# GpSimd's key, value and gamma products behind the turned inverse, and the lower blocks read by ScalarE

## The chip, the cores and the metric

The kernel runs on the eight cores of one Trainium2 chip. Each core computes its own part, half of the 1024 tokens of one of the four batches; no core waits for another. The metric is the device time of the slowest core in microseconds.

## What is computed

Two transformer layers act on tokens of 128 channels. The first has softmax attention (8 heads of 64) and a small gated feed-forward part. The second has a gated delta rule with 4 heads of 32 and a feed-forward part with binarised weights:

```python
def step(state, inp):                       # second layer, for each token
    qt, kt, vt, at, bt, ot = inp
    old   = einsum('bhvk,bhk->bhv', state, kt)
    erase = einsum('bhv,bhk->bhvk', old, kt)
    write = einsum('bhv,bhk->bhvk', vt, kt)
    state = a4 * (state - b4 * erase) + b4 * write
    read  = _rmsnorm(einsum('bhvk,bhk->bhv', state, qt))
    out   = ot * (read @ W_out + b_out) * ramp
x = x + attn0(layernorm(x)) + ffn0(layernorm(x))
x = x + delta_rule(layernorm(x)) + ffn1(layernorm(x))
```

The recurrence is not run token by token. The tokens stand in sub-blocks of 32; in each sub-block and head the couplings of the keys form a lower triangular 32x32 matrix, whose inverse gives all its steps at once, and a state of 32x32 is carried from sub-block to sub-block.

## The kernel before

A core holds 1024 tokens as 8 tiles of 128 and needs the second layer for them in two halves of four tiles (s = 0 and s = 1). Half 0 is prepared under the attention's last tiles; half 1 follows the attention, in `after_attention`, which every engine has as a list of calls written out by hand. Engines run their own lists in order and meet at semaphores (`S(name)`, `count(name, s)`).

For a half there are 16 systems (4 tiles by 4 heads), each with four sub-blocks of 32 tokens along the 128 partitions. The steps that matter here, in half 1:

- `f_kk` (line 1965, VectorE): the couplings `Lc` = products of keys times `gam_b`, [128, 16, 32].
- `solve_start`, `solve_rows`, `solve_turn` (lines 2096 to 2124, VectorE): the two 16x16 diagonal blocks of every coupling matrix are inverted row by row. For row i one product writes `terms` (line 2108, 2 i i elements) and one reduction (line 2112) writes row i of `Tt`. Between the rows stand the state sums of half 0 (line 2029: `St[n+1]` = PE's product + `Bc`), the clamps and the silu products. The solve ends with the inverse `Tc` (semaphore T_ready) and its 32x32-block transpose `Zc`, the turned inverse (semaphore Z_ready).
- `merge_below` (line 645, GpSimd): `Bm` = `Lc` times the mask `lower_left`, which keeps rows 16 to 31 and columns 0 to 15 of each coupling block.
- `b_first` (line 869, ScalarE): four copies (`spread`, line 790) lay the four 32-row stripes of `Bm` on the block diagonal of the cleared `Bx`, [128, 16, 128].
- `b_y`, `b_zy` (PE, line 1315) and `b_join` (VectorE): `Bx` times `Zc`, then `Tx` times that, join the two 16x16 inverses to the 32x32 one, in two sets of 8 systems (16 matmul records each). Then `b_w` multiplies `Tx` with `Rv`.
- `last_keys` (line 584, GpSimd; each product is recorded at line 548): `bD` = beta times decay, `Rv`'s key half = keys times `bD`, `Kd` = keys times decay, `gam_m` (stored in `laG`) = `gam` times a mask, `Rv`'s value half = values times beta. Readers: `b_w` (Rv), `b_ab` (Kd), VectorE's `f_gam_t` (gamma, line 1957, called after state sum 10 of half 0).
- behind it on GpSimd: `decay_diagonal` (`decI`, read by VectorE at line 2006), `last_out_gates` (`ogr`), `gated_bias` (two products into `sq`), `last_queries` (`Qd`).

GpSimd's list for half 1 reads: `last_gates(1)`, wait for `Lt` (the transposed couplings), `merge_below(1, 1)`, `last_keys(1, 1)`, wait for Z_ready, `decay_diagonal(1, 1)`, `last_out_gates(1)`, `gated_bias(1, 1)`, `last_queries(1, 1)`. ScalarE's has `b_maps(0)`, `b_first(1)`, `f_decay(1, 1)`, `f_sigmoids(1, 6, 3)` (three steps over `ce` of the value path, line 781), which VectorE's silu product of the value path (line 1882) waits for. Then PE turns that product, runs a part of a convolution and, in turn, a state matmul (line 1389) and a hidden-layer product (line 1228).

Of the kernel before, what the change touches and what calls it, by code (L numbers as in the profile page):

```python
# [6 lines left out]
ALU = mybir.AluOpType  # L7
ACT = mybir.ActivationFunctionType
# [5 lines left out]
P = 128  # L14
# [8 lines left out]
def build(nc, A, out):  # L23
# [16 lines left out]
    SUB = 32  # L40
    NB = P // SUB
    GH = CH * H1
    SOLVED = SUB // 2
# [8 lines left out]
    with ExitStack() as ctx:  # L52
        def sb(name, shape, dt=F32):
            return ctx.enter_context(nc.sbuf_tensor(name, shape, dt))
# [58 lines left out]
        def count(name, s):  # L113
            _, steps = shared.get(name, (name, [name]))
            assert name not in (first_only if s else last_only)
            earlier = sum(len([x for x in steps if x not in (first_only if half else last_only)]) for half in range(s))
            now = [x for x in steps if x not in (first_only if s else last_only)]
            return earlier + now.index(name) + 1


        def S(name):
            name = shared.get(name, (name,))[0]
            if name not in sems:
                sems[name] = ctx.enter_context(nc.semaphore(name))
            return sems[name]
# [43 lines left out]
        compact = masks[:, 2 * P + NB:2 * P + NB + 4 * SUB].rearrange("p (k j) -> p k j", j=SUB)  # L169
        upper_rows, lower_rows = masks[:, 2 * P + NB + 4 * SUB:][:, 0:1], masks[:, 2 * P + NB + 4 * SUB:][:, 1:2]  # L170
        eye, below, upto_c = compact[:, 0, :], compact[:, 1, :], compact[:, 2, :]
        lower_left = compact[:, 3, :]


        xn1 = sb("xn1", [P, CH, D])
# [35 lines left out]
        Bx = sb("Bx", [P, GH, P])  # L211
# [57 lines left out]
        sb = persistent  # L269
# [3 lines left out]
        Lc = sb("Lc", [P, 2, GH, SUB])  # L273
# [2 lines left out]
        Tx = sb("Tx", [P, GH, P])  # L276

        Dt = sb("Dt", [P, SOLVED, SUB])
        Bm = sb("Bm", [P, GH, SUB])
        Tc = sb("Tc", [P, GH, SUB])  # L280
        Zc = sb("Zc", [P, 2, GH, SUB])
        decI = sb("decI", [P, NB, CH, SUB])
# [194 lines left out]
        def _(g):  # L477
# [64 lines left out]
            def clear(buffer, tiles):  # L542
                g.wait_ge(S("scores_done"), tiles * ROW)
                g.memset(buffer, 0.0).then_inc(S("back_zero"), 1)


            def tt(out, a, b, op, done=None):
                ins = g.tensor_tensor(out, a, b, op)
                if done:
                    ins.then_inc(S(done), 1)  # L550


            def over(ap, shape, at):
                return ap.unsqueeze(at).to_broadcast(shape)

            G3 = [P, GH, SUB]
# [14 lines left out]
            def last_gates(s):  # L571
                g.wait_ge(S("sg_ready"), count("sg_ready", s))
                tt(gam_b[:, :, :].rearrange("p (g h) j -> p g h j", g=CH), over(sg[:, :, H1:2 * H1], G4, 3),
                   below.unsqueeze(1).unsqueeze(1).to_broadcast(G4), ALU.mult, "bm_ready")
                g.wait_ge(S("la_ready"), count("la_ready", s))
                tt(laG[:, :, :], over(la.rearrange("p g h -> p (g h)"), G3, 2), over(below, G3, 1), ALU.mult, "laG_ready")
                g.wait_ge(S("gam_ready"), count("gam_ready", s))
                g.wait_ge(S("bm_ready"), count("bm_ready", s))
                tt(gam_b[:, :, :], gam_b[:, :, :], gam[:, :, :], ALU.mult, "gam_b_ready")
                tt(laX[:, :, :].rearrange("p g (h e) -> p g h e", h=H1), over(la, G4, 3),  # L580
                   ones[:, :].unsqueeze(1).unsqueeze(1).to_broadcast(G4), ALU.mult, "laX_ready")
# [60 lines left out]
                tt(Kd[:, p, :, :], kn, over(dec[:, p, 16:32], G3, 2), ALU.mult, "Kd_ready")  # L642


            def merge_below(s, p):
                g.wait_ge(S("Lc_ready"), count("Lc_ready", s))
                tt(Bm[:, :, :], Lc[:, p, :, :], over(lower_left, G3, 1), ALU.mult, "Bm_ready")


            def decay_diagonal(s, p):  # L650
                if s:
                    g.wait_ge(S("At_ready"), s)
                tt(decI[:, :, :, :], dec[:, p, 32:48].rearrange("p (g q) -> p q g", g=CH).unsqueeze(3).to_broadcast([P, NB, CH, SUB]),
                   eye.unsqueeze(1).unsqueeze(1).to_broadcast([P, NB, CH, SUB]), ALU.mult, "decI_ready")
# [14 lines left out]
            front_gates(0, 0)  # L669
            front_decays(0, 0)  # L670
            clear(Tx[:, :, :], 8)
            merge_below(0, 0)
            clear(Ax, 8)
            g.wait_ge(S("PT_turned"), turned_before(NP))
            g.memset(St[:, :, :], 0.0).then_inc(S("back_zero"), 1)
            g.wait_ge(S("conv1_done"), count("conv1_done", 1))
            decay_diagonal(0, 0)
            last_gates(1)
            g.wait_ge(S("Lt_ready"), count("Lt_ready", 1))
            merge_below(1, 1)  # L680
            last_keys(1, 1)
            g.wait_ge(S("Z_ready"), count("Z_ready", 1))
            decay_diagonal(1, 1)
            last_out_gates(1)
            gated_bias(1, 1)
# [3 lines left out]
        def _(act):  # L689
# [3 lines left out]
            def first_root(y, x, t, nth):  # L693
                act.wait_ge(S("root_in"), nth)
                act.activation(t, x, ACT.Ln).then_inc(S("root_log"), 1)
                act.wait_ge(S("root_log"), nth)
                act.activation(y, t, ACT.Exp, scale=-0.5).then_inc(S("root_exp"), 1)
# [88 lines left out]
            def spread(s, dst, src, done, after):  # L786
                act.wait_ge(S(after), count(after, s))
                for q in range(NB):
                    r = slice(q * SUB, (q + 1) * SUB)
                    ins = act.activation(dst[r, :, q * SUB:(q + 1) * SUB], src[r, :, :], ACT.Copy)  # L790
                ins.then_inc(S(done), 1)


            def f_x1T(s):
                if s:
                    act.activation(x1T_last[:, 0:3], x1T[:, CH * P - 3:], ACT.Copy)
                cp(s, x1T_of(s)[:, :], bank(6), "x1T_ready", "xn1_turned")
                if s:
                    return

                act.activation(qkv_in[:, :, 0:3], qkv_in[:, :, CH * P:CH * P + 3], ACT.Copy).then_inc(S("halo_ready"), 1)
# [37 lines left out]
            def f_la(s):  # L839
                cp(s, la, al[:, :, :], "la_ready", "al_ready", ACT.Ln)  # L840
# [25 lines left out]
                    cp(s, kqT[:, :, 1, :], bank(keys_bank(s, 0)).rearrange("p (g t) -> p g t", g=CH), "qT_ready", "qn_turned")  # L866


            def b_first(s):
                act.wait_ge(S("back_zero"), 2)  # L870
                spread(s, Bx[:, :, :], Bm[:, :, :], "Bx_ready", "Bm_ready")


            def b_inverse(s):
                act.wait_ge(S("back_zero"), 3)
                spread(s, Tx[:, :, :], Tc[:, :, :], "Tx_ready", "T_ready")
# [30 lines left out]

            def front_slot(k):
                if k == 64:
                    b_first(0)  # L910
                if k == 65:
                    b_inverse(0)
                if k == FRONT["stats"]:
                    first_root(rstd[:, 0:CH], ve[:, 0:CH], rms2[:, 0:CH], 3)
                if k == FRONT["x1T"]:
                    f_x1T(0)
                for i in (1, 2):
                    if k == FRONT["qkv"][i]:
                        f_qkv(0, (i,))
                if k in FRONT["sigmoid"]:  # L920
                    f_sigmoids(0, *FRONT["sigmoid"][k])
                if k == FRONT["la"]:
                    f_la(0)
                if k == FRONT["roots"]:
                    f_logs(0)
                if k == FRONT["gam"]:
                    f_gam(0)
                if k == FRONT["dec"]:
                    f_decay(0, 0)
                if k in FRONT["keys"] and FRONT["keys"][k] == 1:  # L930
                    f_keys(0, (1,))
# [14 lines left out]
            def after_attention():  # L946
                first_root(rstd[:, CH:], ve[:, CH:], rms2[:, CH:], 4)
                b_join(0)
                f_x1T(1)
                f_sigmoids(1, 0, 6)  # L950
                l_squares(1)
                f_la(1)
                f_logs(1)
                f_gam(1)
                f_keys(1, (1,))
                b_maps(0)
                b_first(1)
                f_decay(1, 1)
                f_sigmoids(1, 6, 3)
                l_values()  # L960
                f_hidden(1, range(FT))
                act.preload_act_table_set(EXP_LN_TABLE)
                f_sigmoids(1, 9, 3)
                b_inverse(1)
                b_join(1)
                l_squares(0)
                l_query_logs()
                f_keys(1, (0,))
                b_w(1)
                spread(1, Px[:, :, :], Pc_of(1), "Px_ready", "Pc_ready")  # L970
                b_maps(1)
                b_mo(1)
                b_read(0)
                b_turned(0)
                for part in range(1, len(READS)):
                    b_read(part)
                    b_turned(part)
# [1392 lines left out]
```

## Time and profile before

| what | us |
|---|---|
| median of three runs | 317.25 (316.71 to 318.69) |
| the profiled execution, its own time | 317.87 |
| its span on the slowest core (core 1) | 316.1 |
| spans of the eight cores | 306.9 to 316.1 |
| busy: PE / VectorE / ScalarE / GpSimd | 261.9 / 200.2 / 141.0 / 66.2 |

All times below are microseconds from the start of the span. PE is TensorE, DVE VectorE, ACT ScalarE, POOL GpSimd. The profile has, among others, the chain of work that ended last, followed back from the last instruction, and timelines by engine, where an arrow in brackets names the idle time ahead of an instruction and what ended it. Half 0's solve lies between 183 and 214, half 1's between 240 and 267.4.

### The profile page before, as it was taken

What the parts mean: (1) busy time and instruction counts of PE and PEld (TensorE: products, weight loads), DVE (VectorE), ACT (ScalarE), POOL (GpSimd) and SP (SyncE); (2) the same over time, 40 slices, a digit from 0 to 9 for tenths busy, and PEclk for the clock granted to TensorE, in tenths of its full rate; (3) what the DMA queues carried; (4) which work ended last, traced back from release to release, by engine and by line L of the source; (5) the groups of instructions that cost most, each with busy time, mean ns of one, the idle gap of its engine ahead of it and who ended that gap; (6) DMA issues with size and microseconds to landing.
All of it is one profiled execution on the core that took longest, in us unless ns stands there. A gap on an engine that the chain in (4) does not pass through costs nothing.

```text
span 316.1 us, 6605 instructions; the slowest of 8 cores (306.9 to 316.1 us)
## 1 busy us (share of the span) xinstructions
PE 261.9 (83%) x2597; PEld 184.8 (58%) x2597; DVE 200.2 (63%) x470; ACT 141.0 (45%) x323; POOL 66.2 (21%) x70
## 2 busy tenths in 40 slices
PE   0498779989888899998999999869876972989964
PEld 0344567465455665675776767659662531979842
DVE  3526564774753574878574799994665697273455
ACT  1223542546453566497443455455430757215021
POOL 1300130001693000844140000510151141410000
PEclk9999976999999999999999999997995997599965
DMA  4853000000000000000000000000000000000001
GB/s 115 204 90 118 2 1 0 0 2 2 0 0 2 0 4 0 2 0 2 2 1 2 3 3 0 2 2 0 0 2 2 3 0 0 0 2 5 2 2 34
DMA packets 9567, 4.84 MB, mean 15 GB/s; under 512 B 5184, under 2 KB 9152, under 8 KB 9536
## 3 DMA queue, kind: packets, MB, share of 16 engines
q1 hardware_dynamic: 9536, 4.42, 5.7%
q8 instruction: 21, 0.34, 0.4%
q14 instruction: 10, 0.08, 0.1%
HBM read 4.15 MB, written 0.26 MB: 14 GB/s over the span
## 4 chain that ended last, share of the span: by engine, by line
PE 57%; DVE 26%; ACT 9%; issue 5%; DMA 1%; POOL 0%; SPq 0%; ACTq 0%; DVEq 0%
PE ps_all L1572 9%; PE ps_all L1592 8%; PE ps_all L1315 7%; PE ps_all L1555 7%; PE ps_all L1149 5%; DVE terms L2108 3%; DVE nb L2205 3%; PE ps_all L1202 2%; DVE Tt L2112 2%; ACT PT L1004 2%; PE ps_all L1623 2%; ACT ce L781 2%; PE ps_all L1389 2%; ACT Pbuf L1013 2%; PE ps_all L1101 2%
## 5 line engine op out<-in xcount | busy, mean ns | idle before, releaser
L2205 DVE TENSOR_REDUCE nb<-ps_all 128x1 f32<-128x128 f32 (+7 forms) x64 | 45.3, 750 | 21.7 <-PE ps_all L1579 21.4
L1004 ACT ACTIVATE PT<-ps_all 128x384 f32<-128x384 f32 (+3 forms) x48 | 21.9, 489 | 59.8 <-PE ps_all L1555 59.8
L1592 PE MATMUL ps_all<-PT,V 128*64 128x128 f32 x576 | 39.0, 279 | 10.7 <-ACT PT L1004 10.4
L1013 ACT ACTIVATE Pbuf<-ps_all,nb 128x128 f32<-128x128 f32 (+7 forms) x64 | 46.9, 743 | 1.8 <-DVE nb L2205 1.7
L1555 PE MATMUL ps_all<-ident,Pbuf 128*128 128x128 f32 x288 | 44.5, 281 | 2.8 <-ACT Pbuf L1013 1.4
L1592 PEld LDWEIGHTS ps_all<-PT,V 128*64 128x64 f32 x576 | 31.7, 138 | 18.5 <-issue 17.6
L2090 DVE COPY PT<-ps_all 128x384 f32<-128x384 f32 (+3 forms) x48 | 25.2, 552 | 25.7 <-PE ps_all L1555 25.3
L1572 PE MATMUL ps_all<-K,Qp 64*128 64x512 f32 (+3 forms) x192 | 40.2, 523 | 0.1
L1555 PEld LDWEIGHTS ps_all<-ident,Pbuf 128*128 128x128 f32 x288 | 31.5, 142 | 9.0 <-issue 5.2
L1572 PEld LDWEIGHTS ps_all<-K,Qp 64*128 64x128 f32 x192 | 16.1, 188 | 14.4 <-issue 13.4
L1315 PE MATMUL ps_all<-Zc,Bx 128*128 128x128 f32 (+3 forms) x64 | 12.3, 377 | 7.4 <-DVE Zc L2124 7.4
L1315 PEld LDWEIGHTS ps_all<-Zc,Bx 128*128 128x128 f32 x64 | 12.1, 292 | 7.6 <-issue 7.6
L2108 DVE TENSOR_TENSOR terms<-Tt,Lt 128x2 f32<-128x2 f32 (+14 forms) x30 | 15.6, 520 | 0.5
L2029 DVE TENSOR_TENSOR St<-ps_all,Bc 128x32 f32<-128x32 f32 x31 | 5.8, 188 | 15.5 <-PE ps_all L1389 15.2
L1389 PEld LDWEIGHTS ps_all<-St,Qp 128*128 128x128 f32 x62 | 10.5, 205 | 7.9 <-DVE St L2029 6.4
L1202 PE MATMUL ps_all<-x1T_last,taps 128*128 128x512 f32 x24 | 13.7, 694 | 0.9 <-DVE Lc L1965 0.9
L1389 PE MATMUL ps_all<-St,Qp 128*128 128x32 f32 x62 | 12.2, 280 | 2.0 <-DVE St L2029 1.9
L1013 ACT ACTIVATION_READ_ACCUMULATOR Pbuf<-ps_all,nb 128x1 f32 x64 | 13.3, 208 | 0.0
L510 POOL TENSOR_TENSOR ce<-cy 128x512 f32<-128x512 f32 x2 | 2.1, 1040 | 50.3 <-ACT cy L716 50.3
L2082 DVE COPY K<-ps_all 128x512 f32<-128x512 f32 x8 | 5.5, 692 | 10.9 <-PE ps_all L1149 10.9
L1579 PEld LDWEIGHTS ps_all<-causal,identb 128*128 128x128 bf16 x64 | 3.7, 98 | 15.0 <-issue 14.5
L781 ACT ACTIVATE ce<-ce 128x512 f32<-128x512 f32 x15 | 9.5, 631 | 5.7 <-DVE ce L1888 5.4
(260 smaller groups left out, 463.1 us busy)
## 6 DMA issues: line engine op xcount, KB each, us to landing
taps<-taps_dram SPq DMA_DIRECT2D x1, 768.0 KB, 4.6
X<-in_L_attn_tokens_dram SPq DMA_DIRECT2D x2, 256.0 KB, 3.6
hT<-in_L_ffn_w_dram SPq DMA_DIRECT2D x2, 256.0 KB, 4.6
kqT<-in_L_attn_wv_dram SPq DMA_DIRECT2D x1, 256.0 KB, 4.2
wq_sb<-in_L_attn_wq_dram SPq DMA_DIRECT2D x1, 256.0 KB, 5.1
wk_sb<-in_L_attn_wk_dram SPq DMA_DIRECT2D x1, 256.0 KB, 5.9
wo_sb<-in_L_attn_wo_dram SPq DMA_DIRECT2D x1, 256.0 KB, 6.0
Tt<-unit_dram SPq DMA_DIRECT2D x1, 256.0 KB, 9.2
```

What stands on the lines that cost most here:

```text
L781: ins = act.activation(out, src, func, **kw)
L1004: act.activation(turned_weights(p, 1)[:, first * P:last * P], turn_bank(part)[:, 0:(last - first) * P], ACT.Copy).then_inc(S("PTb_copied"), 1)
L1013: act.activation(weights_of(p, hh)[:, 0:W], heads_banks(p, hh)[:, 0:W], ACT.Exp, bias=nb[:, u:u + 1], accum_out=rs[:, u:u + 1]).then_inc(S ...
L1202: ins = pe.matmul(bank(qkv_bank(1, i)), taps[:, i, k, :], x1T_last[:, k:k + CH * P], start=(k == 0), stop=(k == 3))
L1315: return pe.matmul(bank(at)[:, c:c + m], lhs[:, i, :], flat[:, i * n:i * n + m], start=True, stop=True)
L1389: pe.matmul(state_bank(s), Ax[:, n % NB, n // NB, :], St[:, state_before(s, n), :], start=True, stop=True).then_inc(S(f"AS{n}_done"), 1)
L1555: ins = pe.transpose(turn_bank(part)[:, (j - first) * P:(j - first + 1) * P], weights_of(p, hh)[:, j * P:(j + 1) * P], ident[:, :])
L1572: pe.matmul(heads_banks(p, hh)[:, c * 512:c * 512 + w], Qp[r, tile, pair, :], K[r, pair, c * 512:c * 512 + w], start=True, stop=False)
L1592: ins = pe.matmul(bank(5)[64 * hh:64 * hh + 64, pair * P:(pair + 1) * P], V[:, j, (2 * pair + hh) * E:(2 * pair + hh + 1) * E], turned_wei ...
L2090: v.tensor_copy(turned_weights(p, 0)[:, first * P:last * P], turn_bank(part)[:, 0:(last - first) * P]).then_inc(S("PTa_copied"), 1)
L2108: v.tensor_tensor(part, Tt[:, 0:i, :, 0:i].rearrange("p c b j -> p b c j"), Lt[:, 0:i, :, i].rearrange("p j b -> p b j").unsqueeze(2).to_b ...
L2205: v.tensor_reduce(nb[:, u:u + 1], heads_banks(p, hh)[:, 0:W], AX.X, ALU.max, negate=True).then_inc(S("max_ready"), 1)
```

## The change

GpSimd no longer makes `Bm`, in either half; the tile and its mask view go. ScalarE's `b_first` reads `Lc` itself, as soon as `Lc` is complete: for each stripe it copies columns 0 to 15 of the 16 systems, scaled by the column `lower_rows` of the masks (0 for rows 0 to 15, 1 for rows 16 to 31). Columns 16 to 31 of each block of `Bx` keep the zeros of the clearing. On GpSimd the wait for `Lt` goes, and the wait for Z_ready moves ahead of `last_keys(1, 1)`.

```diff
-        lower_left = compact[:, 3, :]
...
-        Bm = sb("Bm", [P, GH, SUB])
...
-            def merge_below(s, p):
-                g.wait_ge(S("Lc_ready"), count("Lc_ready", s))
-                tt(Bm[:, :, :], Lc[:, p, :, :], over(lower_left, G3, 1), ALU.mult, "Bm_ready")
...
             clear(Tx[:, :, :], 8)
-            merge_below(0, 0)
             clear(Ax, 8)
...
             last_gates(1)
-            g.wait_ge(S("Lt_ready"), count("Lt_ready", 1))
-            merge_below(1, 1)
+            g.wait_ge(S("Z_ready"), count("Z_ready", 1))
             last_keys(1, 1)
-            g.wait_ge(S("Z_ready"), count("Z_ready", 1))
             decay_diagonal(1, 1)
...
-            def b_first(s):
+            def b_first(s, p):
                 act.wait_ge(S("back_zero"), 2)
-                spread(s, Bx[:, :, :], Bm[:, :, :], "Bx_ready", "Bm_ready")
+                act.wait_ge(S("Lc_ready"), count("Lc_ready", s))
+                for q in range(NB):
+                    r = slice(q * SUB, (q + 1) * SUB)
+                    ins = act.activation(Bx[r, :, q * SUB:q * SUB + SOLVED], Lc[r, p, :, 0:SOLVED], ACT.Copy, scale=lower_rows[r, :])
+                ins.then_inc(S("Bx_ready"), 1)
```

## Rows read from the trace of the kernel before

**Rows 1.** The table of cores: span, mean granted TensorE clock.

```profile
core 1: 316.1 us, clock 0.930
```

**Rows 2.** The chain that ended last: start, us, engine, tile, line.

```profile
248.55 0.63 ACT Bx L790
...
250.47 0.63 ACT Bx L790
...
266.64 0.72 DVE Zc L2124
```

**Rows 3.** GpSimd's timeline, core 1: start, duration, line, operation, tiles, idle before.

```profile
242.30 1.26 POOL L548 TENSOR_TENSOR Bm<-Lc,masks 128x512 f32<-128x512 f32 x1 [5.73 <-DVE Lt L2101]
...
253.78 1.27 POOL L548 TENSOR_TENSOR laG<-gam,masks 128x512 f32<-128x512 f32 x1
255.52 1.05 POOL L548 TENSOR_TENSOR Rv<-tok,sg 128x512 f32<-128x512 f32 x1 [0.47 <-ACT tok L781]
267.43 1.07 POOL L548 TENSOR_TENSOR decI<-dec,masks 128x512 f32<-128x512 f32 x1 [10.87 <-DVE Zc L2124]
...
271.16 1.27 POOL L548 TENSOR_TENSOR sq<-sq,b2row 128x512 f32<-128x512 f32 x1
```

**Rows 4.** VectorE's timeline, core 1, second solve and joins.

```profile
242.64 0.94 DVE L2108 TENSOR_TENSOR terms<-Tt,Lt 128x8 f32<-128x8 f32 x1
...
245.79 0.69 DVE L2006 TENSOR_TENSOR Yc<-decI,ps_all 128x512 f32<-128x512 f32 x1 [1.11 <-PE ps_all L1372]
...
253.34 0.69 DVE L1882 TENSOR_TENSOR cy<-ps_all,ce 128x512 f32<-128x512 f32 x1 [1.40 <-ACT ce L781]
253.95 1.41 DVE L2108 TENSOR_TENSOR terms<-Tt,Lt 128x162 f32<-128x162 f32 x1
...
255.86 1.07 DVE L2108 TENSOR_TENSOR terms<-Tt,Lt 128x200 f32<-128x200 f32 x1
...
258.06 0.18 DVE L2029 TENSOR_TENSOR St<-ps_all,Bc 128x32 f32<-128x32 f32 x1
...
271.67 0.68 DVE L1882 TENSOR_TENSOR cy<-ps_all,ce 128x512 f32<-128x512 f32 x1
...
275.43 0.70 DVE L1957 STREAM_TRANSPOSE gam_t<-laG 128x512 f32<-128x512 f32 x1
...
278.02 0.19 DVE L2029 TENSOR_TENSOR St<-ps_all,Bc 128x32 f32<-128x32 f32 x1 [1.82 <-PE ps_all L1389]
```

**Rows 5.** VectorE's timeline, core 1, the same two rows of the first solve.

```profile
197.07 0.44 DVE L2108 TENSOR_TENSOR terms<-Tt,Lt 128x162 f32<-128x162 f32 x1
...
197.90 0.53 DVE L2108 TENSOR_TENSOR terms<-Tt,Lt 128x200 f32<-128x200 f32 x1
```

**Rows 6.** TensorE's timeline, core 1, from the state matmuls into the joins.

```profile
256.00 0.41 PE L1389 MATMUL ps_all<-St,Qp 128*128 128x32 f32 x2 [0.33 <-DVE St L2029]
...
258.79 0.30 PE L1389 MATMUL ps_all<-St,Qp 128*128 128x32 f32 x2
...
259.88 0.30 PE L1389 MATMUL ps_all<-St,Qp 128*128 128x32 f32 x2
...
267.50 3.60 PE L1315 MATMUL ps_all<-Zc,Bx 128*128 128x128 f32 x16 [6.24 <-DVE Zc L2124]
...
271.34 3.60 PE L1315 MATMUL ps_all<-Zc,Bx 128*128 128x128 f32 x16
...
277.60 0.39 PE L1389 MATMUL ps_all<-St,Qp 128*128 128x32 f32 x2
```

**Rows 7.** ScalarE's groups by line and shape: busy us, mean ns, idle before.

```profile
L808 ACT ACTIVATE cy<-ps_all,conv_w 128x512 f32<-128x512 f32 x2 | 1.4, 695 | 1.3 <-PE ps_all L1191 1.3
...
L781 ACT ACTIVATE Yc<-ps_all 128x256 f32<-128x256 f32 x4 | 1.5, 384 | 7.9 <-PE ps_all L1315 7.9
...
L810 ACT ACTIVATE qkv_in<-ps_all 128x512 f32<-128x512 f32 x2 | 1.2, 604 | 0.0
```

**Rows 8.** TensorE's timeline, core 2, the second set of the first join.

```profile
264.19 1.95 PE L1315 MATMUL ps_all<-Zc,Bx 128*128 128x128 f32 x16
```

More of the change, by code:

```diff
@@ L909, in front_slot @@
                 if k == 64:
-                    b_first(0)
+                    b_first(0, 0)
                 if k == 65:
@@ L956, in after_attention @@
                 b_maps(0)
-                b_first(1)
+                b_first(1, 1)
                 f_decay(1, 1)
```

## The prediction

> **What bounds the kernel now.** I first read the table of cores [rows 1]: the slowest core's span is 316.1 us, its run took 317.87 us, so 1.77 us lie around the span; the median of the three runs shown, 317.25 us, is 0.62 us under that run. The sum below is made on this execution and then carried to the median. Next the chain that ended last [rows 2]: in the stretch of the change it runs through ScalarE's four spreads of Bm into Bx, the exponentials of the value path behind them, VectorE's silu product of the value path, and the rows of the second solve to their end in Zc. From 248.55 to the end of Zc at 267.36 a microsecond saved on ScalarE or VectorE can therefore be one of the span. The GpSimd timeline [rows 3] and the VectorE timeline [rows 4] are held side by side: while GpSimd multiplies two SBUF tiles, VectorE's terms products (two SBUF inputs as well) end only after GpSimd's instruction has ended. The product of row 9 (162 elements) starts at 253.95 under the gamma product (253.78 to 255.05) and takes 1.41 us; that of row 10 (200 elements) starts at 255.86 under the product into Rv (255.52 to 256.57) and takes 1.07. The same two in the first half, with GpSimd idle, take 0.44 and 0.53 [rows 5]. Row 2 (8 elements) shows it too: 0.94 us under Bm at 242.30 [rows 3, 4].
>
> **What is removed, priced.** (a) Bm of the second half: 1.26 us of GpSimd, and most of row 2's 0.94 us. This is worth nothing at the end: after row 4 VectorE sits idle 1.11 us until PE's state maps arrive at 245.79 [rows 4], and this idle time just grows. (b) Bm of the first half: GpSimd clears Ax about a product earlier, and ScalarE's first spread is shorter. Both lie under attention work and ahead of a solve that ends later than either, so I cost them at nothing; without that cover it would be a gain of at most one product, 1.26 us.
>
> (c) Rows 9 and 10 of the second solve lose their stalls: 1.41 becomes 0.44 and 1.07 becomes 0.53, so VectorE has 0.97 + 0.54 = 1.51 us less to do. Not all of it reaches the end, because state sums of the first half stand between the rows and need PE. Write s for the start of the silu product (253.34). The state sum behind VectorE's clamp (at 258.06) is now at s + 4.72 [rows 4]. PE could have begun the state matmul of 256.00 some 0.33 us earlier, at 255.67 = s + 2.33, and waited for VectorE [rows 6]. From one state matmul to the next, with a hidden-layer matmul between them, is 259.88 - 258.79 = 1.09 us, and from a state matmul to VectorE's sum 278.02 - 277.60 = 0.42 [rows 4, 6]. Without the stalls the sum thus comes at s + 2.33 + 1.09 + 0.42 = s + 3.84: PE sets it, and VectorE idles for the rest. The gain is 4.72 - 3.84 = 0.88 us; the other 0.63 of the 1.51 turns into waiting for PE. Bounds: 0.88 and 1.51; I take 0.9, as each engine's order of instructions is fixed. From there on the rows are longer and VectorE is the limit again, as before.
>
> **What is added, priced.** (d) ScalarE's b_first reads Lc with a scale from a column of the masks, 256 elements for each of 32 partitions instead of 512. Now one spread starts 0.64 us after the other (248.55 to 250.47 is three of them) [rows 2]. No row shows a 32x256 copy from SBUF with such a scale. The nearest: from 512 to 256 elements a PSUM copy falls from 604 to 384 ns, by 220, and a scale from a column costs 695 - 604 = 91 ns more [rows 7]. So 0.64 - 0.22 + 0.09 = 0.51 us each, 2.04 for four instead of 2.56: a gain of 0.5 us. Bounds: half the elements in half the time, 0.32 each, gain 1.28; nothing saved by the size and the scale on top, 0.73 each, loss 0.36. I take 0.5, since both differences come from this engine's own rows. The new wait, for Lc, adds nothing: Bm, which reads Lc, began at 242.30 [rows 3], long before 248.55.
> A rule of the Trainium skill differs here: "ScalarE: Activation LUTs", section "What ACT_TABLE_LOAD costs", has activations that stand back to back overlap by about 93 ns, and gives 186 ns plus 0.833 ns an element plus 93 ns for a pointer operand. By that an estimate of 0.40 us each follows, a gain of 0.95 in place of 0.5. The trace does not agree for these copies: each is 0.63 us long and they stand 0.64 apart [rows 2].
> What ScalarE gains is handed on: the exponentials and then the silu product start earlier by as much, since VectorE sat idle 1.40 us ahead of that product, for ScalarE [rows 4].
>
> **What is moved.** (e) bD, two products into Rv, one into Kd and the gamma product now wait for Z, and stand on GpSimd ahead of decI, the output gates, two bias products and Qd; no DMA goes with them. Z comes 0.5 + 0.9 = 1.4 us earlier, so GpSimd takes up at 266.0 where decI started at 267.43. bD, which is smaller than the others, and the first two products cost at most 1.05 each, the gamma product 1.27 (253.78 to 255.05) [rows 3]: gamma is ready by 266.0 + 4.42 = 270.4 and Rv, one product later, by 271.5. Who waits for them: VectorE's transpose of gamma, due at 275.43 - 1.4 = 274.0 [rows 4], so 3.6 us to spare; PE's product with Rv follows the joins, later than 277.60 - 1.4 [rows 6]. The old remainder, from decI to the end of the last bias product, took 272.43 - 267.43 = 5.0 us [rows 3] and ends by 276.5, again before anybody behind the joins wants it. Cost: nothing. PE's joins hide it; without them five instructions, up to 5.5 us, would lie on the path.
> VectorE's work beside GpSimd's new window (266.0 to 276.5) reads PSUM: state sums and the query's silu product. The silu product at 271.67 took 0.68 us under a bias product that runs from 271.16 to 272.43, the one at 253.34 took 0.69 [rows 3, 4]: not held up. The gamma transpose reads SBUF alone, and no row shows one beside a GpSimd product. Bounds: 0, or a whole product, 1.27. Behind it VectorE sits idle 1.82 us before 278.02 [rows 4], so either end is hidden.
>
> **Sum.** 0.5 (d) + 0.9 (c) = 1.4 us. This execution: 317.87 - 1.4 = 316.5. The median: 317.25 - 1.4 = 315.8 or so. By the bounds of (c) and (d) the gain lies between 0.88 - 0.36 = 0.5 and 1.51 + 1.28 = 2.8, so between 314.5 and 316.7.
>
> **The rivals.**
> 1. *The clock gives a set back.* PE stands idle 6.24 us before the first join and then runs at half rate: the sets of 16 matmuls at 267.50 and 271.34 take 3.60 us each on the slowest core, while on core 2 the second set takes 1.95 [rows 6, 8]. Cores thus differ by 3.60 - 1.95 = 1.65 us in when the rate returns. If the shift lets the slowest core return a set earlier: 315.8 - 1.65 = 314.2. The idle stretch keeps its length, since both its ends move, which speaks for neither way.
> 2. *The clock takes one more (slower than before).* The third set, Tx times Yc, stays at half rate too. Price 1.65 us; it decides as soon as its price exceeds the 1.4 gained: 315.8 + 1.65 = 317.5, 0.2 slower than before. Against it: on the slowest core 2.66 us lie between the end of the second set (274.94) and the state matmul behind the third (277.60), too little for a slow set [rows 6].
> 3. *The ScalarE copies overlap* (as by the rule above): they gain the more that lies toward their bound, 0.95, and the sum is 1.85: 315.4.
> 4. *It does not do what it says*: rows 9 and 10 stay long because something other than GpSimd's products delays them. Then only (d) counts: 317.25 - 0.5 = 316.8. Against it stand three rows that are long exactly under a product, and twins that are not [rows 3 to 5].
> 5. *The moved products are late*: gamma comes after its reader. This needs more than 3.6 us of delay on GpSimd and costs each microsecond beyond; with 3 beyond, 315.8 + 3 = 318.8. Products of 4.4 us would have to take 11.
>
> **How the numbers follow.** Chances: the forecast (gain 0.9 to 1.7) 0.54; rival 1 0.14; rival 2 0.09; rival 3 0.10; rival 4 0.09; rival 5 0.04. The likeliest gives 315.8. The runs before spread from 316.71 to 318.69, so a median of few runs moves by some tenths. A range from 314.0 to 317.4 takes in rivals 1, 3 and 4 and the bounds, and leaves out rivals 2 and 5 and some of the spread: about 2 in 10. One per cent, about what a measurement of this kernel can tell from no change, is 3.17 us. Faster by more than that (under 314.1) needs rival 1 and the upper bounds together: 0.11. Slower by more (over 320.4) needs rival 5 at its worst or two more slow sets: 0.04. Within 1%: 0.85.
>
> **What would show it.** Right: row 9's and 10's products at 0.44 and 0.53 us, row 2's at some 0.2; four spreads into Bx in about 2.0 us; VectorE idle ahead of the silu product 0.9 us instead of 1.40; from the silu product to the state sum behind the clamp 3.8 us instead of 4.7, and to PE's first join 13.3 instead of 14.2; GpSimd busy from Z on for some 10 us with no reader waiting. Wrong: VectorE waiting for GpSimd ahead of the gamma transpose, long products elsewhere in place of those two, or a third set at half rate.

## The result and the profile after

The changed kernel takes 319.61 us (median of 12 runs) beside 316.98 us for the kernel before in the same job; the ratio is 1.0105, with an interval of 1.0061 to 1.0149. Executions in which the cores of one die were held back at a lower clock, or that took over 1.5% longer than the fastest of their kernel, are left out of this and every later ratio, though not of the medians. So the kernel became slower by about 1%, where 315.8 us (314.0 to 317.4) was forecast.

The profiled execution of the changed kernel took 319.5 us. From its table of cores, core 2 and the slowest, which answers to [rows 1]:

```profile
core 2: 309.1 us, clock 0.951
...
core 7: 317.7 us, clock 0.917
```

VectorE's timeline of the changed kernel, core 7, which answers to [rows 4] (lines of the code stand 2 to 10 lower than before):

```profile
238.65 0.17 DVE L2102 TENSOR_TENSOR terms<-Tt,Lt 128x8 f32<-128x8 f32 x1
...
249.00 0.69 DVE L1876 TENSOR_TENSOR cy<-ps_all,ce 128x512 f32<-128x512 f32 x1 [0.90 <-ACT ce L771]
249.61 0.43 DVE L2102 TENSOR_TENSOR terms<-Tt,Lt 128x162 f32<-128x162 f32 x1
...
250.54 0.50 DVE L2102 TENSOR_TENSOR terms<-Tt,Lt 128x200 f32<-128x200 f32 x1
...
252.59 0.19 DVE L2023 TENSOR_TENSOR St<-ps_all,Bc 128x32 f32<-128x32 f32 x1 [0.22 <-PE ps_all L1383]
...
261.19 0.71 DVE L2118 STREAM_TRANSPOSE Zc<-Tc 128x512 f32<-128x512 f32 x1
...
270.05 0.70 DVE L1951 STREAM_TRANSPOSE gam_t<-laG 128x512 f32<-128x512 f32 x1
```

ScalarE's timeline of the changed kernel, core 7, the four spreads into Bx:

```profile
244.70 2.06 ACT L864 ACTIVATE Bx<-Lc,masks 32x256 f32<-32x256 f32 x4
```

Rows 9 and 10 take 0.43 and 0.50 us, row 2 takes 0.17, the idle time ahead of the silu product is 0.90, and the four spreads take 2.06. The state sum behind the clamp comes at 252.59, 3.59 us after the silu product. These steps came about as forecast, and what they add up to can be read on all eight cores. From the start of the product into Lc to the end of Zc the kernel before takes 27.3 to 27.9 us (mean 27.68), the changed one 25.7 to 26.5 (mean 26.10): 1.6 us gained.

What was lost lies behind Zc. TensorE's timeline of the changed kernel, core 7, the sets of 16 matmuls of the joins, which answers to [rows 6]:

```profile
262.05 3.59 PE L1309 MATMUL ps_all<-Zc,Bx 128*128 128x128 f32 x16 [6.25 <-DVE Zc L2118]
...
265.88 3.60 PE L1309 MATMUL ps_all<-Zc,Bx 128*128 128x128 f32 x16
...
270.89 3.60 PE L1309 MATMUL ps_all<-Yc,Tx 128*128 128x128 f32 x16
...
275.65 3.60 PE L1309 MATMUL ps_all<-Yc,Tx 128*128 128x128 f32 x16
...
279.49 3.66 PE L1309 MATMUL ps_all<-Rv,Tx 128*128 128x128 f32 x16
...
286.63 2.93 PE L1309 MATMUL ps_all<-Rv,Tx 128*128 128x128 f32 x16
```

Five sets run at half rate and a sixth partly so, where the slowest core before had two [rows 6]. The table of stretches shows the granted clock: time of the stretch, its length, TensorE's busy time with its matmuls, granted clock (1.00 is 2.4 GHz, 0.50 is 1.2 GHz), DMA. First core 7 of the changed kernel:

```profile
252.00:256.00 4.00, 3.80 (x15) 1.00 0.00 0
256.00:260.00 4.00, 0.00 (x0) 0.74 0.00 0
260.00:264.00 4.00, 1.95 (x9) 0.50 0.00 0
...
284.00:288.00 4.00, 3.27 (x137) 0.50 0.02 4
288.00:292.00 4.00, 4.00 (x149) 0.92 0.02 4
```

Then core 1 of the kernel before:

```profile
264.00:268.00 4.00, 0.50 (x2) 0.60 0.00 0
268.00:272.00 4.00, 4.00 (x21) 0.50 0.00 0
272.00:276.00 4.00, 4.00 (x24) 0.62 0.00 0
276.00:280.00 4.00, 3.72 (x34) 1.00 0.01 4
```

In both the rate falls while TensorE stands idle ahead of Zc, for 6.24 us before and 6.25 after. By stretches of 2 us, it comes back some 10 us later before the change (fall near 264.8, return near 275.1), and some 31 us later after it (257.9 and 288.6), although TensorE works nearly without a break from 262 on. The number of sets at half rate, and the time from the end of Zc to the end of the span, core by core:

| | core 0 | 1 | 2 | 3 | 4 | 5 | 6 | 7 | mean |
|---|---|---|---|---|---|---|---|---|---|
| before, slow sets | 2 | 2 | 1 | 1 | 2 | 1 | 2 | 2 | |
| before, Zc to end | 48.8 | 48.8 | 46.7 | 46.8 | 49.0 | 46.8 | 48.8 | 48.8 | 48.04 |
| after, slow sets | 3 | 3 | 1 | 2 | 2 | 3 | 3 | 5 | |
| after, Zc to end | 51.2 | 51.4 | 46.8 | 49.2 | 48.7 | 51.2 | 51.2 | 55.8 | 50.68 |

One slow set goes with 46.7 to 46.8 us, two with 48.7 to 49.2, three with 51.2 to 51.4, and five with 55.8: each further one costs 2 to 2.4 us. Cores with the same number need the same time within half a microsecond in both kernels, with GpSimd's products beside the joins or not. In these two executions the mean core gains 1.58 us ahead of Zc and loses 2.64 behind it, 1.1 us in all. A single execution says little on that balance: over the eight executions that count, the spans of the changed kernel's cores have a mean of 311.8 us, and in the four later jobs those of the kernel before have 310.9 to 311.9. The mean core is thus about where it was; for the changed kernel's own job the record has no spans of the kernel before's cores. The time is that of the slowest core, and there the spread counts: core 7, with five slow sets, ends 4 us after the next.

GpSimd's timeline of the changed kernel, core 7, which answers to [rows 3]:

```profile
261.98 0.22 POOL L546 TENSOR_TENSOR bD<-sg,dec 128x16 f32<-128x16 f32 x1 [29.17 <-DVE Zc L2118]
...
264.35 1.27 POOL L546 TENSOR_TENSOR laG<-gam,masks 128x512 f32<-128x512 f32 x1
...
270.30 1.26 POOL L546 TENSOR_TENSOR sq<-sq,b2row 128x512 f32<-128x512 f32 x1
```

It is busy from Zc for 9.6 us. Gamma is ready at 265.62, 4.4 us ahead of the transpose that reads it (270.05), and that transpose takes 0.70 us as before, beside GpSimd's bias products.

### The profile page after: what moved, and what is told of

Its sections match the earlier page's. It is cut to its first block, busy times and chain, and to the rows that moved or that the text cites. A ratio compares the mean times of both kernels' runs of the same rounds, so it can differ in the third digit from the quotient of the medians.

```text
span 317.7 us, 6602 instructions; the slowest of 8 cores (309.1 to 317.7 us)
## 1 busy us (share of the span) xinstructions
PE 264.3 (83%) x2597; PEld 188.9 (59%) x2597; DVE 197.9 (62%) x470; ACT 139.9 (44%) x323; POOL 63.6 (20%) x68
## 4 chain that ended last, share of the span: by engine, by line
PE 60%; DVE 23%; ACT 9%; issue 5%; DMA 1%; POOL 0%; SPq 0%; ACTq 0%; DVEq 0%
PE ps_all L1309 10%; PE ps_all L1566 8%; PE ps_all L1586 8%; PE ps_all L1549 7%; PE ps_all L1143 5%; DVE nb L2199 3%; DVE terms L2102 3%; PE ps_all L1196 3%; PE ps_all L1383 2%; ACT PT L998 2%; DVE Tt L2106 2%; PE ps_all L1617 2%; ACT ce L771 2%; ACT Pbuf L1007 2%; PE ps_all L1095 2%
## 5 line engine op out<-in xcount | busy, mean ns | idle before, releaser
L1383 PEld LDWEIGHTS ps_all<-St,Qp 128*128 128x128 f32 x62 | 11.5, 221 | 6.6 <-DVE St L2023 4.7
L2102 DVE TENSOR_TENSOR terms<-Tt,Lt 128x2 f32<-128x2 f32 (+14 forms) x30 | 13.3, 442 | 0.5
```

The source lines that it names most:

```text
L1383: pe.matmul(state_bank(s), Ax[:, n % NB, n // NB, :], St[:, state_before(s, n), :], start=True, stop=True).then_inc(S(f"AS{n}_done"), 1)
L2102: v.tensor_tensor(part, Tt[:, 0:i, :, 0:i].rearrange("p c b j -> p b c j"), Lt[:, 0:i, :, i].rearrange("p j b -> p b j").unsqueeze(2).to_b ...
```

## The experiments

Two theories stood at first. **A:** the rate of TensorE decides; the change moved the end of Zc, and with it the joins, to a place where the rate stays low for longer. **B:** GpSimd's products, which now run beside the joins, cost the joins, wherever they fall. In the table the columns are means over the eight cores of the profiled execution. A slow set is one of 2.95 us or more; at full rate one takes 1.87 to 2.00.

| kernel | Lc to Zc | Zc to end | sum | slow sets by core | ratio to before |
|---|---|---|---|---|---|
| before | 27.68 | 48.04 | 75.72 | 2 2 1 1 2 1 2 2 | 1 |
| changed | 26.10 | 50.68 | 76.78 | 3 3 1 2 2 3 3 5 | 1.0105 [1.0061, 1.0149] |
| a_delay1 | 26.73 | 49.49 | 76.22 | 3 1 2 3 2 3 2 2 | 1.0015 [0.9951, 1.0080] |
| a_delay2 | 27.34 | 49.45 | 76.79 | 2 5 2 2 2 2 1 2 | 0.9992 [0.9930, 1.0054] |
| b_delay3 | 29.76 | 49.07 | 78.83 | 2 1 1 4 4 4 1 1 | 1.0149 [1.0091, 1.0207] |
| b_moved | 26.72 | 50.77 | 77.49 | 3 2 3 5 3 2 1 3 | none |
| a_warm | 26.11 | 52.67 | 78.78 | 0 0 1 1 0 1 1 1 | 1.0028 [0.9953, 1.0103] |
| b_warm | 27.69 | 51.77 | 79.46 | 0 1 1 1 0 1 0 0 | 1.0223 [1.0162, 1.0285] |
| a_warm5 | 26.22 | 46.43 | 72.65 | 2 0 0 0 0 0 0 0 | 0.9843 [0.9777, 0.9909] |
| b_warm5 | 27.90 | 47.96 | 75.86 | 0 0 2 2 2 1 1 2 | 0.9970 [0.9931, 1.0010] |
| b_warm7 | 27.72 | 45.19 | 72.91 | 0 on all | 0.9929 [0.9882, 0.9975] |
| a_warm7 | 26.22 | 46.25 | 72.47 | 0 on all | 0.9866 [0.9825, 0.9907] |
| a_warm7_bias | 26.21 | 48.51 | 74.72 | 1 on all | 0.9955 [0.9915, 0.9995] |
| a_warm7_late | 26.19 | 45.27 | 71.46 | 0 on all | 0.9816 [0.9759, 0.9872] |

**Zc moved by idle work: a_delay2, a_delay1, b_delay3.** VectorE makes two, one or three more transposes (0.71 us each) into a tile that nothing reads, ahead of the inverse. The first two start from the changed kernel, the third from the kernel before.

```diff
             def solve_turn(s):
+                for i in range(2 if s else 0):
+                    v.transpose(spare[:, i, :], Tt[:, :, :, :].rearrange("p c b i -> p (c b i)"))
```

> The changed kernel with two more 32x32-block transposes of Tt into a spare tile on VectorE (about 0.73 us each, 1.45 together) ahead of the one that makes Dt, so that Z comes that much later, as late as in the kernel before. Nothing else is changed; the spare tile is not read. Theory A (the clock: what decides is how long after TensorE's last return to the full rate Z falls; before it was 22.4 to 23.6 us on the cores and one or two sets of the joins ran at half rate, after it was 19.7 to 21.9 and one to five did): the distance is again 21.2 to 23.4, most cores have 1 or 2 slow sets, and the kernel, though it does more, is faster than the changed one: about 317.0. Theory B (GpSimd's products beside the joins are what costs, wherever Z falls): the slow sets stay, 319.6 + 1.5 = 321.1.

Measured: ratio 0.9992, median 317.04 us beside 318.22. With two needless transposes the changed kernel is no slower than the kernel before, and faster than without them (the intervals, up to 1.0054 and from 1.0061, do not meet). GpSimd's products are beside the joins in both. That is for A, against B, which had 321.1. The profiled execution was the slowest of the six (320.32): seven cores have one or two slow sets, as A said, one has five, and its sum in the table is no better than the changed kernel's. The evidence here is the ratio.

> The changed kernel with one transpose (0.73 us) ahead of Dt. Theory A: Z falls 20.5 to 22.7 us after the last return of the full rate, between the changed kernel and a_delay2: 2 or 3 slow sets on most cores, time between 317.0 and 320.3, about 318.5. Theory B: 319.6 + 0.7 = 320.3.

Measured: ratio 1.0015, median 319.35 us, 18 slow sets on eight cores against 22 in the changed kernel. It lies between the two, but its interval meets both others: inconclusive by itself.

> The kernel before with three such transposes ahead of Dt (2.2 us): GpSimd's products stay where they were, only Z comes later. Theory A: the distance from the last return of the full rate to Z grows to 24.6 to 25.8 us, which no trace has shown so far; if the count of slow sets goes by that distance it changes, up to 3 or more, and the time is then above 317.0 + 2.2 = 319.2, by up to 2.2 for each further set: some 321.5. Theory B: one or two slow sets as before, 319.2.

Measured: ratio 1.0149, median 323.0 us beside 318.22, 4.8 more for 2.1 us of work. The products stand under the solve here, as in the kernel before. Still, on three cores four sets run slow. TensorE's timeline of b_delay3, core 3:

```profile
267.00 3.59 PE L1316 MATMUL ps_all<-Zc,Bx 128*128 128x128 f32 x16 [8.03 <-DVE Zc L2127]
...
280.61 3.27 PE L1316 MATMUL ps_all<-Yc,Tx 128*128 128x128 f32 x16
```

Slow sets multiply without the moved products: for A. Five other cores have one or two at the same shift, so what a given shift does is not settled by these runs.

**Only the wait moved: b_moved.** The kernel before, Bm and its spreads kept, with GpSimd's wait for Zc ahead of the key, value and gamma products.

```diff
             merge_below(1, 1)
+            g.wait_ge(S("Z_ready"), count("Z_ready", 1))
             last_keys(1, 1)
-            g.wait_ge(S("Z_ready"), count("Z_ready", 1))
```

> The kernel before with the wait for Z moved ahead of last_keys and nothing else: GpSimd still makes Bm, behind Lt, and ScalarE still spreads it. Rows 9 and 10 of the solve lose their stalls, row 2 keeps its own: Z comes 0.9 us earlier than before. Theory A: the distance from the last return of the full rate is 21.5 to 22.7 us, where cores have shown 2 or 3 slow sets: time 316.5 to 318.5. Theory B: GpSimd's products now lie beside the joins and cost what they cost in the changed kernel: 319.6 + 0.5 = 320.

Measured: 321.17 us, the median of four runs, beside 319.88 of the kernel before on that chip; too few for a ratio. A's figure, 316.5 to 318.5, missed, and B's 320 is the nearer one. VectorE's timeline of b_moved, core 3:

```profile
250.26 0.69 DVE L1882 TENSOR_TENSOR cy<-ps_all,ce 128x512 f32<-128x512 f32 x1 [1.39 <-ACT ce L781]
250.87 0.43 DVE L2108 TENSOR_TENSOR terms<-Tt,Lt 128x162 f32<-128x162 f32 x1
...
251.81 0.51 DVE L2108 TENSOR_TENSOR terms<-Tt,Lt 128x200 f32<-128x200 f32 x1
```

The rows are short and the idle time ahead of the silu product is the old one, 1.39. Lc to Zc falls by 27.68 - 26.72 = 0.96 us; the changed kernel's 26.10 leaves 0.62 for the spreads. This splits the gain roughly as the prediction did. The time did not follow, but not for B's reason: 22 sets run slow, and the core with one slow set needs 46.8 us from Zc to the end and those with three 51.2 to 51.4, the same as in the other two kernels. What missed is the notion that the shift alone would tell the number of slow sets.

**TensorE kept busy up to Zc.** If the rate is the cause, it must go away when TensorE has work in its idle stretch. Matmuls whose result nothing reads are put behind the state products that run under the solve, ahead of the joins. First 46 small ones, in the changed kernel and in the kernel before.

```diff
                 b_state(0, 8)
+                for _ in range(46):
+                    pe.matmul(bank(3)[:, 256:256 + P], ident[:, :], ident[:, :], start=True, stop=True)
                 b_y(1, (0,))
```

> The changed kernel with 46 matmuls of ident with ident (128x128, into 128 columns of bank 3 that nobody reads) behind the last state matmul ahead of the joins, so that TensorE does not stand idle for 6.25 us there. Theory A: the clock doesn't fall ahead of the joins, every set takes 1.95 us, and from Z to the end a core needs about 44.7 us instead of 46.8 to 55.8: the time falls to about 311. Theory B: what GpSimd's products cost is no matter of the clock, and the end stays 2 to 4 us behind that of the kernel before with the same matmuls.

> The kernel before with the same 46 matmuls. Theory A: its one or two slow sets go too, some 2 to 4 us less than 317.0, about 312.5; and since neither kernel has slow sets in the joins now, the changed one shows the gain that its solve has: it is 1.4 to 1.6 us faster than this one. Theory B: this one is 2.6 us faster than the changed one with the same matmuls, as it was without them.

Measured: ratios 1.0028 [0.9953, 1.0103] and 1.0223 [1.0162, 1.0285]; the times forecast, 311 and 312.5, missed, and the changed kernel is the faster of the two, as A had it. The matmuls were too many: 10.5 us of work where 6.25 us were idle, so the joins begin 4 us late. The first five sets take 1.87 to 1.97 us on all cores of both. The sixth takes 3.67 on five cores of a_warm and 3.1 to 3.7 on four of b_warm. TensorE's timeline of a_warm, core 2, shows a gap ahead of it, which the profile puts down to "issue" (the engine waited for nothing that the profile shows):

```profile
255.60 10.52 PE L1480 MATMUL ps_all<-ident 128*128 128x128 f32 x92
...
283.16 0.39 PE L1298 MATMUL ps_all<-kqT 32*32 32x32 f32 x22 [2.76 <-issue]
283.48 3.67 PE L1309 MATMUL ps_all<-Rv,Tx 128*128 128x128 f32 x16
```

Neither is a price of the change, but filled idle time does hold the rate. Next five matmuls of 512 columns.

```diff
+                for _ in range(5):
+                    pe.matmul(bank(3), ident[:, :], x1T_last[:, 3:3 + CH * P], start=True, stop=True)
```

> The changed kernel with 5 matmuls of ident with x1T_last (128x512, 1.1 us each, into bank 3, which nobody reads before the joins write it) behind the last state matmul ahead of the joins; the 46 small ones of a_warm took 10.5 us and made the joins wait some 4 us, these take 5.4 of the 6.25 us of idleness. Theory A (the clock): every set of the joins takes 1.95 us, the joins start on time, and from Z to the end a core needs 44.9 to 45.2 us (a_warm's 49.1 less the 4.1 by which its joins were late): cores at 305 to 308, the slowest some 309, time about 311. Theory B (GpSimd's products beside the joins cost something that is not the clock): from Z to the end stays above 46.7.

> The kernel before with the same 5 matmuls. Theory A: its sets take 1.95 us too; from Z to the end it needs the same 44.9 to 45.2 us as a_warm5, and Z comes 1.5 us later after Lc than there (27.6 against 26.1 us): time about 312.5, the changed kernel 1.5 us faster than this one. Theory B: from Z to the end it needs less than a_warm5 and is not slower.

Measured: a_warm5 314.43 us beside 319.88, ratio 0.9843, and on seven cores no slow set. The matmuls take 4.54 us and TensorE waits 1.92 us more for Zc, so the joins aren't late. Yet Zc to the end is 46.2 us on those seven, 1.3 more than the 44.9 of two cores of b_warm5 that also kept the rate. In b_warm5 (317.3 us, ratio 0.9970 [0.9931, 1.0010]) the six other cores, on both dies, lost the rate again in the first sets. So there is no sign that GpSimd's products hold the rate down: they stand beside the joins in a_warm5 and not in b_warm5. Both kernels still leave 1.9 us idle; with seven matmuls 0.2 us are left:

> The kernel before with seven 128x512 matmuls instead of five between TensorE's last state product and the inverse, so that TensorE stands idle about 0.1 us instead of 1.9 us ahead of the joins. Theory A (the number of sets at half rate decides; with the rate held, the change is worth what its own steps are worth): all sets of 16 at 1.94-1.95 us on most cores, inverse to end 44.9 us as on the two cores of b_warm5 that kept the rate, start of Lc to end 27.7 + 44.9 = 72.6 us, a time near 315.5 (ratio 0.99). Theory C (where the idle time lies makes no difference, the rate falls at its place whatever TensorE does in those 1.8 us): six cores lose the rate again, sets of 2.4-3.6, inverse to end 48.3-50.3, time 317.3.

> The changed kernel with the same seven matmuls. With the rate held in both, this run against b_warm7 prices the change itself. If the earlier inverse (1.6 us) were all of it: start of Lc to end 26.1 + 44.9 = 71.0 us, 1.6 us less than b_warm7. If the moved products cost what a_warm5 shows beside the kept rate (VectorE's copies into Tx 1.90 us beside GpSimd's last product against 1.18 us, and 0.48 against 0.17 us for the step ahead of them): inverse to end 46.2, 26.1 + 46.2 = 72.3 us, only 0.3 us less than b_warm7.

Measured: every set of every core in both takes 1.94 to 2.00 us. TensorE's timeline of a_warm7, core 4:

```profile
255.12 6.26 PE L1480 MATMUL ps_all<-x1T_last,ident 128*128 128x512 f32 x14
261.60 1.94 PE L1309 MATMUL ps_all<-Zc,Bx 128*128 128x128 f32 x16 [0.22 <-DVE Zc L2120]
```

Theory C, that the filling does not matter, falls. Against the kernel before, b_warm7 gains 2.8 us behind Zc with nothing else changed (48.04 to 45.19), so the slow sets and their price are shown to come from the idle stretch. The change itself, with the rate held, brings 72.91 - 72.47 = 0.44 us in place of 1.5: Zc comes 1.50 us earlier, and 1.06 is lost behind it. The ratios say faster too, but their intervals meet; over the 11 and 10 executions that count, the mean core takes 307.4 us with the change and 308.3 without. VectorE's timeline shows the loss, a step on the root's input and two times four copies into Tx. In b_warm7, core 4:

```profile
268.89 0.17 DVE L1940 TENSOR_SCALAR ss<-ss 128x16 f32<-128x16 f32 x1
...
269.52 1.18 DVE L1974 COPY Tx<-Zc 32x256 f32<-32x256 f32 x4
...
272.51 1.71 DVE L1974 COPY Tx<-Zc 32x256 f32<-32x256 f32 x4
```

In a_warm7, core 4, VectorE and then GpSimd's last bias product:

```profile
269.33 0.49 DVE L1934 TENSOR_SCALAR ss<-ss 128x16 f32<-128x16 f32 x1
...
270.28 1.91 DVE L1968 COPY Tx<-Zc 32x256 f32<-32x256 f32 x4
```

```profile
269.88 1.27 POOL L546 TENSOR_TENSOR sq<-sq,b2row 128x512 f32<-128x512 f32 x1
```

The copies are 0.73 us longer and the step ahead of them 0.32, together nearly all of the 1.06 lost. GpSimd's run now lasts until 271.15, across both; in b_warm7 it ends before. So B was right in a small way, where the joins run at full rate. In the changed kernel itself the slow sets hide this: the first copies take 1.18 us on all eight cores, and only on core 2, with its one slow set, does the step ahead of them take 0.43.

**The bias products moved: a_warm7_bias, a_warm7_late.** The first puts them behind the query product. The second also waits there for VectorE's last copies.

```diff
-            gated_bias(1, 1)
             last_queries(1, 1)
+            g.wait_ge(S("Txb_ready"), count("Txb_ready", 1))
+            gated_bias(1, 1)
```

(The line with the wait is in a_warm7_late alone.)

> a_warm7 with one step of GpSimd moved: the two products of the gated bias go behind those of the queries, so that GpSimd's run after the inverse ends 2.6 us earlier, before VectorE's copies into Tx. If GpSimd beside those copies is what costs the 1.0 us: copies back to 1.2 us, the step ahead of them to 0.17 us, inverse to end 45.2-45.4 us and the time 0.8-1.0 us under a_warm7 (the second set of copies may pay 0.2 us, as the bias now runs beside it). If it is not: inverse to end stays 46.2 and the times are equal.

Measured: ratio 0.9955, 314.43 us beside 317.07, slower than a_warm7. VectorE's timeline, core 2:

```profile
268.19 0.17 DVE L1934 TENSOR_SCALAR ss<-ss 128x16 f32<-128x16 f32 x1
...
268.82 1.18 DVE L1968 COPY Tx<-Zc 32x256 f32<-32x256 f32 x4
...
271.81 3.73 DVE L1968 COPY Tx<-Zc 32x256 f32<-32x256 f32 x4
```

The first copies are free, as expected. The second, now beside the query and both bias products, take 3.73 us instead of 1.71, a loss of ten times the 0.2 that I had put down. (The 1.71 us are themselves beside the query product; core 7 of the changed kernel, where that product has ended, makes these copies in 1.18.) TensorE then waits 3.12 us in place of 1.10, its rate falls, and the last set takes 3.1 to 3.7 on all cores. TensorE's timeline, core 2:

```profile
275.90 1.47 PE L1298 MATMUL ps_all<-kqT 32*32 32x32 f32 x128 [3.12 <-DVE St L2025]
277.30 3.09 PE L1309 MATMUL ps_all<-Rv,Tx 128*128 128x128 f32 x16
```

That the loss moved with the products confirms its cause.

> a_warm7 with the two products of the gated bias behind those of the queries, as in a_warm7_bias, but held there until VectorE has made its last copies into Tx. If what GpSimd costs after the inverse is only that it runs beside those copies: first copies 1.18, second 1.71 us as in a_warm7, the bias done some 17 us after the inverse, 8 us ahead of its reader, inverse to end 45.2 us (a_warm7 46.2) and the time 1.0 us under a_warm7's, near a ratio of 0.983. If running later costs in itself, or the earlier joins only move TensorE to where its rate falls again: sets of 3 us and more, inverse to end 47 or above, no faster than a_warm7.

Measured: ratio 0.9816 [0.9759, 0.9872], 310.92 us beside 318.48. VectorE's timeline, core 2, then GpSimd's:

```profile
270.34 0.17 DVE L1935 TENSOR_SCALAR ss<-ss 128x16 f32<-128x16 f32 x1
...
270.97 1.18 DVE L1969 COPY Tx<-Zc 32x256 f32<-32x256 f32 x4
...
273.96 1.71 DVE L1969 COPY Tx<-Zc 32x256 f32<-32x256 f32 x4
```

```profile
275.75 1.27 POOL L546 TENSOR_TENSOR sq<-ogr,b_out 128x512 f32<-128x512 f32 x1 [1.12 <-DVE Tx L1969]
```

Zc to the end is 45.27, 0.98 under a_warm7, and the whole stage 72.91 - 71.46 = 1.45 us under b_warm7: the 1.4 us that the prediction had worked out, now at the end of the span. It beats the kernel before by 1.3 to 2.4%, and with it the changed one. That it beats a_warm7 rests on the stage alone, as the ratios' intervals meet.

## Why the prediction was wrong

**What held.** (a), (b): row 2 fell to 0.17 us and the idle time ahead of the state maps grew to 2.03, so nothing reached the end from there. (c): from the start of the silu product to the end of Zc every core takes 14.0 us before and 12.9 in both b_moved and the changed kernel, 1.12 less, for the 0.9 taken of the bounds 0.88 and 1.51; the state sum came at s + 3.59 instead of s + 3.84, and PE set it as worked out. (d): 2.06 us for four spreads where 2.04 was worked out, and 0.50 us less idle time ahead of the silu product for the 0.5. The copies stand 0.51 apart, so rival 3, the overlap, did not come. Rival 4 did not either. The sum ahead of Zc was 1.6 for 1.4.

**The step that failed** is the one from Zc to the end: "The idle stretch keeps its length, since both its ends move, which speaks for neither way", and the Sum, which carried the 1.4 us to the median as if the joins took the same time at any place. The stretch did keep its length (6.24 and 6.25 us). But equal length did not mean equal clock: the term for the joins, put at nothing, measured 2.6 us on the mean of the profiled cores and 7.0 on the slowest (55.8 for 48.8). That the slow sets come from the idle stretch and make the loss is shown by the filled runs.

What the sum lacked is where in the idle stretch the rate falls. Located by stretches of half a microsecond, the time from that fall to the end of Zc orders all 24 cores of the three kernels with 6.2 us of idle time (the kernel before, the changed one, b_moved): at 1.2 to 1.3 us three sets run slow, at 1.4 to 2.7 two, at 2.9 to 3.7 one, at 4.0 five, at 4.2 to 4.3 three. The eight cores before lay at 1.9 to 3.1, where one or two run slow. An earlier Zc did not shift them all alike: in the changed kernel four lie at 1.2 to 1.5 and four at 2.7 to 4.2. Of the 24 cores of the delayed kernels, whose idle stretch is longer, one contradicts this order (1.9 us, three) and several lie outside it. The order was read afterwards and not tested by a run; why the number goes this way is open.

**Rival 2 was the right one, wrongly weighed.** It had a chance of 0.09 and priced one set at 1.65 us. A further slow set costs 2 to 2.4 us at the end, since the state matmul and the transposes between the sets run at half rate with it (0.61 for 0.39 us, 1.09 for 0.63), and on core 7 three more came and part of a fourth, not one. The argument against it, that 2.66 us were "too little for a slow set", described the kernel before, and said nothing of a rate that returns later. More than one further slow set came in only as "two more slow sets", which with rival 5 had a chance of 0.04, for times over 320.4. The Trainium skill, "TensorE: Matmul & The Clock Gate", section "What's actually happening", has the number of matmuls at the low rate vary from run to run of one kernel, and puts the ramp penalty under 1% of a typical kernel span. Behind this one idle stretch the half rate cost more: from one slow set (46.8 us) to the five of core 7 (55.8) are 9 us of 317.7, 2.8%.

**(e) was right by luck.** "Cost: nothing. PE's joins hide it" held for the readers of the products, but the prediction considered these, VectorE's PSUM reads and the gamma transpose, and left out VectorE's copies into Tx, which read and write SBUF. They are untouched here because the slow joins come after GpSimd is done. With the rate held, that term is 1.06 us, against the 1.50 gained ahead of Zc.

## What to carry to other kernels

Where an engine's clock falls in an idle stretch, a saving ahead of that stretch need not be a saving at the end: look at the granted clock of the stage behind it on all cores, and price the loss for each set that may run slow, on the slowest of the cores and not on one of them. If the idle time can be filled with work of no use, try that first; here seven matmuls were worth 2.8 us behind Zc, more than the 1.5 that the change gains ahead of it. Moved work is to be held against every instruction that it will run beside on its new place, also at the pace that the neighbours would have if they were not slow.

## What the runs showed of the hardware

A half-rate stretch can outlast the idle time that began it by far: 6.25 us idle on core 7, then the half rate until 288.6, through 26 us of nearly unbroken matmuls. On core 2 of the same execution, behind the same idle time, one set ran slow.

VectorE's copies from SBUF to SBUF (32x256) wait for GpSimd's products as its two-input products do: four of them take 1.18 us with GpSimd idle, 1.71 beside the query product, 1.90 beside the end of a bias product, 3.73 beside three products. The Trainium skill, "SBUF — State Buffer", section "SBUF: two separate sides", has the port pair that the two share locked for a whole instruction, by whichever came first, also against a VectorE operation in a two-port mode, and names an fp32 copy within SBUF as one. The 3.73 us fit that, one wait after another. The transpose of gamma, which also reads and writes SBUF, is not held: 0.70 us beside GpSimd's products.

Within the 128 small matmuls (32x32) of a_warm, core 2, TensorE stood still for 2.76 us without a wait that the profile shows, its granted clock fell to 0.50 meanwhile, and the set of 16 just behind ran at half rate.
